# A mixture-of-experts stage run tile by tile in place of turns of three tiles

## The edit

There are 47 tiles, the most that 4096 slots in 16 groups can fill, and they are worked one behind another: TensorE transposes the next gathered tile and the gated result of the tile before, forms gate and up of this tile and the down product of the tile before. The loop turns over four tiles; the buffers of the stages are two in place of three, those of the gathered rows four. A tile's expert is read once and the register kept for the down product, save at the first tile of a turn, where the tile before is read again. The gathers take their indices straight from the table of indices, without a copy of one column first, and are written out as 47 separate instructions. On VectorE the unpacking of bits stands between the gates of the first eight tiles, and in the 32 tiles after those each gate is followed by one pick or one add. Five experts' weights were loaded late, now four.

```diff
-SLOT_TILES = 48
+SLOT_TILES = 2 * B * C // P + EXPERTS - 1
 SLOTS = SLOT_TILES * P
-UNROLL = 3
-TURNS = SLOT_TILES // UNROLL
+UNROLL = 4
+TURNS = (SLOT_TILES + UNROLL - 1) // UNROLL
+LAST_TILES = SLOT_TILES - UNROLL * (TURNS - 1)
+OF_BUFFER = (SLOT_TILES + 1) // 2, SLOT_TILES // 2
+PICK_TURN = 2
...
-LATE_EXPERTS = 5
+LATE_EXPERTS = 4
...
         xg = [w2(T) for _ in range(UNROLL)]
-        xT = [w2(T) for _ in range(UNROLL)]
-        th2 = [w2(EI) for _ in range(UNROLL)]
-        act2 = [w2(EI) for _ in range(UNROLL)]
-        act2T = [w2(EI) for _ in range(UNROLL)]
-        ysb = [w2(T) for _ in range(UNROLL)]
+        xT = [w2(T) for _ in range(2)]
+        th2 = [w2(EI) for _ in range(2)]
+        act2 = [w2(EI) for _ in range(2)]
+        act2T = [w2(EI) for _ in range(2)]
+        ysb = [w2(T) for _ in range(2)]
...
-            def gather_slots(it):
-                for u in range(UNROLL):
-                    if later(it):
-                        pool.wait_ge(S_(f"gathered{u}"), 16 * it)
-                        pool.wait_ge(S_(f"turned{u}"), it)
-                    pool.tensor_copy(cols[:, u:u + 1], ids[:, bass.ds(UNROLL * it + u, 1)]).then_inc(S_(f"col_ready{u}"), 1)
-                    pool.wait_ge(S_(f"col_ready{u}"), 1)
-                    pool.sem_clear(S_(f"col_ready{u}"))
-                    pool.indirect_dma_start(out=xg[u], out_offset=None, in_=x2_rows,
-                                            in_offset=bass.IndirectOffsetOnAxis(ap=cols[:, u:u + 1], axis=0)
-                                            ).then_inc(S_(f"gathered{u}"), 16)
-
-            gather_slots(0)
+            def gather_slots(t):
+
+                n, u = divmod(t, UNROLL)
+                if n:
+                    pool.wait_ge(S_(f"gathered{u}"), 16 * n)
+                    pool.wait_ge(S_(f"turned{u % 2}"), 2 * (n - 1) + u // 2 + 1)
+                pool.indirect_dma_start(out=xg[u], out_offset=None, in_=x2_rows,
+                                        in_offset=bass.IndirectOffsetOnAxis(ap=ids[:, t:t + 1], axis=0)
+                                        ).then_inc(S_(f"gathered{u}"), 16)
+
+            for t in range(UNROLL):
+                gather_slots(t)
...
             add_ffn(TILES - 1)
-            with pool.Fori(1, TURNS) as it:
-                gather_slots(it)
-
-            for u in range(UNROLL):
-                pool.wait_ge(S_(f"y_stored{u}"), 16 * (TURNS))
-                pool.wait_ge(S_(f"dn_done{u}"), TURNS)
+            for t in range(UNROLL, SLOT_TILES):
+                gather_slots(t)
...
+                b, k = u % 2, 2 * it + u // 2
+                sc.wait_ge(S_(f"turned{b}"), k + 1)
+                sc.activation(xT[b], ps[:, b, :], ACT.Copy).then_inc(S_(f"xT_ready{b}"), 1)
+
+            def copy_act2(it, u):
+                b, k = u % 2, 2 * it + u // 2
+                sc.wait_ge(S_(f"act2_turned{b}"), k + 1)
+                sc.activation(act2T[b], ps[:, 2 + b, 0:EI], ACT.Copy).then_inc(S_(f"act2T_ready{b}"), 1)
+
+            def copy_y(it, u):
+                b, k = u % 2, 2 * it + u // 2
+                sc.wait_ge(S_(f"dn_done{b}"), k + 1)
+                if later(it) or u >= 2:
+                    sc.wait_ge(S_(f"y_stored{b}"), 16 * k)
+                sc.activation(ysb[b], ps[:, 4 + u, :], ACT.Copy).then_inc(S_(f"ysb_ready{b}"), 1)
+
+            def expert_turn(it, tiles=UNROLL):
+
+                for u in range(tiles):
+                    before = (it, u - 1) if u else (it - 1, UNROLL - 1)
+                    b, k = u % 2, 2 * it + u // 2
+                    if u + 1 < tiles:
+                        copy_xT(it, u + 1)
+                    elif tiles == UNROLL:
+                        copy_xT(it + 1, 0)
+                    if later(it) or u:
+                        copy_act2(*before)
+                    sc.wait_ge(S_(f"gu_done{b}"), k + 1)
+                    sc.activation(th2[b], ps[:, 2 + b, 0:EI], ACT.Tanh, scale=0.5).then_inc(S_(f"th2_done{b}"), 1)
+                    if later(it) or u:
+                        copy_y(*before)
+
+            copy_xT(0, 0)
             expert_turn(0)
-            expert_turn(1)
-            with sc.Fori(2, TURNS) as it:
+            with sc.Fori(1, TURNS - 1) as it:
                 expert_turn(it)
-            copy_act2(TURNS - 1)
-            copy_y(TURNS - 1)
+            expert_turn(TURNS - 1, LAST_TILES)
+            copy_act2(TURNS - 1, LAST_TILES - 1)
+            copy_y(TURNS - 1, LAST_TILES - 1)
...
+            dve.wait_ge(s.down_done, TILES)
+            dve.wait_ge(s.ffn_added, TILES)
+
+            def gate_expert(it, u):
+                b, k = u % 2, 2 * it + u // 2
+                dve.wait_ge(S_(f"th2_done{b}"), k + 1)
+                dve.scalar_tensor_tensor(th2[b], th2[b], 1.0, ps[:, 2 + b, 0:EI], ALU.add, ALU.mult).then_inc(S_(f"act2_ready{b}"), 1)
+                dve.wait_ge(S_(f"act2_ready{b}"), 2 * k + 1)
+                dve.scalar_tensor_tensor(act2[b], th2[b], 0.5, ps[:, 2 + b, EI:2 * EI], ALU.mult, ALU.mult).then_inc(S_(f"act2_ready{b}"), 1)
+
+            def take_bits(shifts):
+                for sh in shifts:
+                    ins = dve.scalar_tensor_tensor(bits[:, :, :, sh].rearrange("p b m -> p (b m)"), words.rearrange("p b o w -> p (b o w)"), sh,
+                                                   low_bits.broadcast_to([P, 4 * 4 * 16]),
+                                                   ALU.logical_shift_right, ALU.bitwise_and)
+                return ins
...
+            gate_expert(0, 0)
...
+            take_bits(range(0, 3))
+            gate_expert(0, 2)
+            take_bits(range(3, 6))
+            gate_expert(0, 3)
+            link(take_bits(range(6, 8)))
+            gate_expert(1, 0)
+            join_bits(1)
+            join_bits(2)
+            gate_expert(1, 1)
+            join_bits(3)
+            gate_expert(1, 2)
...
+            def pick(c):
+                dve.wait_ge(s.added, c + 1)
+                dve.scalar_tensor_tensor(picked, code, codes[:, bass.ds(c, 1)],
+                                         lut[:, :, bass.ds(c, 1)].broadcast_to([P, 4, T]),
+                                         ALU.is_equal, ALU.mult).then_inc(s.picked_ready, 1)
+
+            def add_picked(c):
+                dve.wait_ge(s.picked_ready, c + 1)
+                dve.tensor_tensor(wl, wl, picked, ALU.add).then_inc(s.added, 1)
+
+            with dve.Fori(PICK_TURN, PICK_TURN + CODES // 2) as it:
                 for u in range(UNROLL):
...
+                    gate_expert(it, u)
...
+            for it in range(PICK_TURN + CODES // 2, TURNS):
+                for u in range(UNROLL if it < TURNS - 1 else LAST_TILES):
+                    gate_expert(it, u)
...
+            def turn_act2(it, u):
+                b, k = u % 2, 2 * it + u // 2
+                if later(it):
+                    pe.wait_ge(S_(f"ysb_ready{b}"), k - 1)
+                pe.wait_ge(S_(f"act2_ready{b}"), 2 * k + 2)
+                pe.transpose(ps[:, 2 + b, 0:EI], act2[b], ident[:, :]).then_inc(S_(f"act2_turned{b}"), 1)
+
+            def expert_of(it, u):
+                return pe.value_load(exp_id[0:1, bass.ds(UNROLL * it + u + 1, 1)], min_val=0, max_val=EXPERTS - 1)
+
+            def expert_gu(it, u, e):
+                b, k = u % 2, 2 * it + u // 2
+                pe.wait_ge(S_(f"xT_ready{b}"), k + 1)
+                for k in range(TC):
+                    ins = mm(ps[:, 2 + b, 0:2 * EI], xT[b][:, k * P:(k + 1) * P],
+                             w_gu[:, bass.ds(e, 1), k, :], k == 0, k == TC - 1)
+                ins.then_inc(S_(f"gu_done{b}"), 1)
+
+            def expert_down(it, u, e):
+                b, k = u % 2, 2 * it + u // 2
+                pe.wait_ge(S_(f"act2T_ready{b}"), k + 1)
+                mm(ps[:, 4 + u, :], act2T[b], w_dn[:, bass.ds(e, 1), :]).then_inc(S_(f"dn_done{b}"), 1)
+
+            def expert_turn(it, tiles=UNROLL):
+                old = None
+                for u in range(tiles):
+                    before = (it, u - 1) if u else (it - 1, UNROLL - 1)
+                    if u + 1 < tiles:
+                        turn_xg(it, u + 1)
+                    elif tiles == UNROLL:
+                        turn_xg(it + 1, 0)
+                    if later(it) or u:
+                        turn_act2(*before)
+                    e = expert_of(it, u)
+                    expert_gu(it, u, e)
+                    if later(it) or u:
+                        expert_down(*before, expert_of(*before) if u == 0 else old)
+                    old = e
+                return old
+
+            turn_xg(0, 0)
             pe.wait_ge(s.late_loaded, 16 * 2 * LATE_EXPERTS)
...
             expert_turn(0)
-            expert_turn(1)
-            with pe.Fori(2, TURNS) as it:
+            with pe.Fori(1, TURNS - 1) as it:
                 expert_turn(it)
-            turn_act2(TURNS - 1)
-            expert_down(TURNS - 1)
+            old = expert_turn(TURNS - 1, LAST_TILES)
```

(104 more changed lines are left out.)

## The computation

```python
# layer 0, feed-forward: 2048 rows, 2 of 16 experts each
probs = softmax(x2 @ gate_w.T)
topk_vals, topk_idx = top_k(probs, 2)
gu = einsum('th,eih->eti', x2, w_gate_up)   # 512 -> 2 * 128
g, u = split(gu, 2)
out_e = einsum('eti,ehi->eth', silu(g) * u, w_down)   # 128 -> 512
...
# layer 1, feed-forward
idx = idx | (qweight[p] >> shifts & 1) << p   # over 4 bit planes
y = x @ take_along_axis(lut4, idx, axis=1).T + bias
```

## Baseline

| | before |
|---|---|
| time, median of 3 runs | 974.11 us (973.58 to 974.61) |
| profiled execution, its own time | 976.56 us |
| its span | 974.7 us |
| busy, share of the span: TensorE (PE) | 88% |
| VectorE (DVE) | 77% |
| ScalarE (ACT) | 27% |
| GpSimd (POOL) | 27% |
| mean granted TensorE clock | 0.961 |

### Its profile

The page is one execution under the profiler, slowest core; times in us unless marked ns, Lnnn a source line. Parts: engine busy times, 40 slices in busy tenths (PEclk is TensorE's granted clock), DMA queues, the critical chain, the costliest instruction groups (busy, mean ns, idle before and its releaser), DMA issues.

```text
span 974.7 us, 21062 instructions
## 1 busy us (share of the span) xinstructions
PE 860.3 (88%) x7920; PEld 548.1 (56%) x7921; DVE 753.9 (77%) x1080; ACT 262.8 (27%) x473; POOL 259.0 (27%) x347
## 2 busy tenths in 40 slices
PE   4779999999999999999999868999999668899996
PEld 1455666466556556664665556666666354555552
DVE  5778888888888898888888776565555468888873
ACT  1111212112111212121121103444444324454452
POOL 2011011111111110111111215565555134544421
PEclk9779999999999999999999978999999969999999
DMA  6011011101110110000000053444543322332310
GB/s 228 3 64 66 24 43 65 65 0 65 65 54 11 65 65 22 11 32 32 0 22 11 2 187 112 150 129 150 162 140 129 135 76 87 90 113 88 97 43 33
DMA packets 32297, 71.46 MB, mean 73 GB/s; under 512 B 6161, under 2 KB 6289, under 8 KB 32017
## 3 DMA queue, kind: packets, MB, share of 16 engines
q1 hardware_dynamic: 25568, 50.15, 14.7%
q0 software_dynamic: 6400, 20.98, 7.8%
q10 hardware_dynamic: 304, 0.01, 0.0%
HBM read 50.14 MB, written 20.97 MB: 73 GB/s over the span
## 4 chain that ended last, share of the span: by engine, by line
PE 56%; DVE 22%; issue 8%; POOL 7%; DMA 4%; ACT 2%; DVEq 1%; POOLq 0%; SPq 0%; ACTq 0%
PE ps L1113 52%; DVE w_exp L772 4%; PE ps L1117 4%; DVE w_exp L742 3%; DVE stats L703 2%; DMA work<-x_rows,cols 2%; DVE X L1017 2%; POOL rstd L403 2%; POOL work L475 2%; POOL veps L400 2%; DVE X L782 1%; DVE X L778 1%; POOL cols L472 1%; DVE work L720 1%; ACT w_exp L675 1%
## 5 line engine op out<-in xcount | busy, mean ns | idle before, releaser
L1113 PE MATMUL ps<-w_exp,work 128*32 128x256 f32 (+1 forms) x1504 | 207.1, 411 | 14.8 <-DVE w_exp L742 8.2
L772 DVE TENSOR_TENSOR w_exp<-ps,work 128x1024 f32<-128x1024 f32 x128 | 152.8, 1218 | 31.3 <-PE ps L1113 31.2
L1113 PEld LDWEIGHTS ps<-w_exp,work 128*32 128x32 f32 (+1 forms) x1504 | 114.9, 137 | 101.6 <-issue 44.7
L1113 PE MATMUL ps<-w_exp,w_att 64*64 64x256 f32 (+1 forms) x2080 | 143.9, 390 | 11.5 <-ACT w_exp L675 11.5
L742 DVE TENSOR_TENSOR w_exp<-work 128x1024 f32<-128x1024 f32 (+1 forms) x96 | 146.5, 1569 | 4.9 <-ACT work L540 4.9
L1113 PEld LDWEIGHTS ps<-work,w_shared 128*128 128x128 f32 x1024 | 119.7, 196 | 13.1 <-issue 13.1
L1113 PE MATMUL ps<-work,w_shared 128*128 128x128 f32 x1024 | 125.9, 282 | 0.0
L400 POOL TENSOR_SCALAR veps<-mv 128x1 f32<-128x1 f32 x64 | 26.0, 406 | 352.1 <-DVE mv L708 352.1
L1113 PE MATMUL ps<-work 32*128 32x256 f32 (+1 forms) x1152 | 92.5, 392 | 29.2 <-DVE w_exp L772 24.0
L1113 PEld LDWEIGHTS ps<-w_exp,w_att 64*64 64x64 f32 (+1 forms) x2080 | 78.1, 135 | 59.1 <-issue 21.9
L1113 PEld LDWEIGHTS ps<-work 32*128 32x128 f32 (+1 forms) x1152 | 64.7, 189 | 72.3 <-issue 68.1
(11 more groups left out here) (149 smaller groups left out, 1026.9 us busy)
## 6 DMA issues: line engine op xcount, KB each, us to landing
y_slots<-work SPq DMA_DIRECT2D x48, 256.0 KB, 2.8
ctx_t<-in_ctx SPq DMA_DIRECT2D x32, 256.0 KB, 2.6
w_exp<-in_w_gu SPq DMA_DIRECT2D x16, 512.0 KB, 3.8
X<-in_x SPq DMA_DIRECT2D x16, 256.0 KB, 4.0
w_exp<-in_w_dn SPq DMA_DIRECT2D x16, 256.0 KB, 4.4
x_rows<-work SPq DMA_DIRECT2D x16, 256.0 KB, 2.0
out<-w_exp SPq DMA_DIRECT2D x16, 256.0 KB, 2.0
w_shared<-in_w_sgu SPq DMA_DIRECT2D x1, 2048.0 KB, 8.7
```

The source lines that it names most:

```text
L772: dve.tensor_tensor(half_slot(n).rearrange("p (w c t) -> p c w t", w=GW, c=4), ps[:, bank:bank + 2, :].rearrange("p b (h w t) -> p (b h) w ...
L1113: return pe.matmul(out, lhsT, rhs, start=start, stop=stop, **kw)
```

## A guess before measuring

TensorE was taken to pace the expert stage. One tile less (3.6 us), 46 steps at 0.23 less (10.6), start (2) and end (1.5) gave 17.7, of which 17 was taken: 957 us, 80% range 951 to 964.

## On the chip

Change in run time: +0.93%.

The changed kernel takes 983.34 us (median of 4 runs, 980.38 to 984.13) against 973.85 us for the kernel before in the same comparison (median of 4, 972.88 to 974.61). The ratio is 1.0093, 95% interval 1.0074 to 1.0112: slower by 9.5 us, where 957 us was forecast.

What follows compares the result with a forecast made beforehand.

Steps and rivals of the forecast that it cites:

- with 0.11 for hand-overs and the one read left, 3.35: Expert stage, TensorE: bare tile estimated at 3.24 us, plus 0.11 for hand-overs and one register read, 3.35 against 3.58 before.
- the 17 forecast: Whole kernel: savings from one tile less, shorter steps, start and end total 17.7 us, of which 17 was taken.
- One tile less, 47 in place of 48: Expert stage: one tile fewer to work, worth 3.6 us.
- The activation is hidden behind a down product and four transposes: Expert stage: 1.18 us from gate-and-up's end to the gated result's transpose, covered by 1.38 us of TensorE work.
- VectorE's steps for layer 1's weight fit between the gates: VectorE, each tile: gate about 0.65 us plus one unpacking step of 2.34 make 3.0, under the 3.35 tile.
- The way to a slower kernel that was named: Tanh ending just after a 2.34 us step begins delays gate and TensorE some 0.7 us in 32 tiles; slower 0.05.
- Late gathers vanish: Expert stage: gathers issued four ahead have some 13 us, so the late ones should vanish.
- The stage's first product 2 us earlier: Stage start: only one tile turned before the first product and the 1.81 us third-gather wait gone, worth 2 us.
- its drain (the work behind the last product) 1.5 us shorter: Stage end: one tile drains in place of three, saving about 1.5 us of the 13.96 before.

## Looking back

### Why the prediction was wrong

The forecast was 957 us; the kernel took 983.34 us, 9.5 us more than before (ratio 1.0093, interval 1.0074 to 1.0112).

*The main cause.* Each tile's expert is read into a register of TensorE directly behind the transpose that waits for the tile before's gated result. The read's load began 0.05 to 0.31 us after the end of that gate in every tile, and never ahead of it. So every tile runs gate-and-up, Tanh, gate, transpose, read, gate-and-up one behind another: 2.02 us from the product's start to the Tanh, 0.93 to the gate's end, 0.06 to the transpose's weight load, 0.95 from there to the next product, together 3.96. That is the measured step of 3.95 us a tile, against 3.58 before. With the read alone moved in front of that transpose, or to the head of the tile, the step was 3.20 us in both, and the times were 949.00 and 947.73 us, 0.975 and 0.976 of the kernel before. With a second read in the same place the time was 1.043 of it, 0.65 us more a tile. With no read, each place in the turn using a fixed expert's weights, it was 946.12 us.

*The step that failed: "with 0.11 for hand-overs and the one read left, 3.35".* The forecast put 3.24 us for a tile's products and transposes and 0.11 on top for hand-overs between engines and the register read. The 3.24 was nearly right: 3.16 was measured with no reads (589.94 to 735.08 in 46 steps) and 3.20 with the reads hidden. The read was priced by the old order, where a down product with its read took 1.07 us in place of 0.86. There five of the six reads of a turn stood between products that were ready, whose 0.86 or 1.73 us ran while the read was under way. The sixth, behind transposes that wait for a gather, showed even then: TensorE idled 0.37 us on "issue" ahead of the first product at 593.57 and 0.38 at 754.70, once in three tiles. The new order has fewer reads, but puts one in every tile behind a wait, where nearly all of it shows. The term came to 0.71 instead of 0.11. The 0.60 us more in 46 steps are 27.6 us; added to 957 they make 984.6, against 983.3 measured. The rest of the sum holds: with the read at the head of the tile the step was 3.20, which is 0.15 under the forecast and worth 6.9 us more in 46 steps than the 17 forecast, together 23.9; measured were 23.7 (971.41 less 947.73).

*One tile less, 47 in place of 48.* Right: 47 tiles ran. At 3.95 us a tile, 47 take 185.7 us, against 171.8 for 48 at 3.58.

*The activation is hidden behind a down product and four transposes.* Right as far as it went: the gate ended at 745.69, as those transposes were ending. But it was argued from TensorE's busy time alone. What stands behind the wait in program order was not looked at: the read began only when the gated result had come, so the time of the activation lay on the chain although TensorE did not idle for it.

*VectorE's steps for layer 1's weight fit between the gates.* Right: in the changed kernel VectorE idled for 0.9 us or more ahead of each gate among its picks and adds. In the last tiles, without any of them, the step was still 3.96 us. The way to a slower kernel that was named, a Tanh that ends just after such a step has begun, did not happen; the kernel became slower in another way.

*Late gathers vanish.* Right: no wait for a gather shows on TensorE in the stage.

*The stage's first product 2 us earlier, its drain (the work behind the last product) 1.5 us shorter.* Right: TensorE's first product came 1.4 us behind its first transposes in place of 3.9, the wait of 1.81 us for a gather had gone, and 5.60 us passed from the last product's start to the end of the last copy. Beyond the tiles at their steps, the drain was 3.2 us before and 1.6 after.

### What to carry to other kernels

A register read is not cheap or dear by itself: put it where the engine still has ready work ahead of it, and never behind an instruction that waits for another engine's result. When tiles are pipelined one behind another, walk one step of the engine's program in order from the last wait to the next long product, and add the latency of everything that stands between; a sum of busy times does not see it. A price read off an old order holds only where the neighbours of the instruction stay the same.

### What the runs showed of the hardware

- A second read of one expert number into a register of TensorE added 0.65 us to a step where it stood behind a wait; one read cost 0.03 us where ready work was queued ahead of it.
- A read in program order behind a transpose that waits for VectorE did not begin ahead of it: its load started 0.05 to 0.31 us after the gate's end in every tile. With the read at the head of the tile it started 1.6 us ahead of the gate's end in a middle tile (708.27 against 709.86 us).
- The time that a read costs is not all shown as idle time: the gap ahead of the product was 0.56 us in the mean (23.9 us in 43 gaps), but the step fell by 0.75 when the read was moved, since its first part lies under the transpose.
- GpSimd's gather instructions stretch beside VectorE's picks. In the changed kernel's timeline one took 2.03 us while a pick of 2.35 us ran, and 0.95 once the picks were over:

```profile
741.76 2.35 DVE L1027 SCALAR_TENSOR_TENSOR w_shared<-w_shared,work 128x2048 f32<-128x2048 f32 x1
...
742.91 2.03 POOL L483 DMA_INDIRECT work<-x_rows,work  x1 [2.19 <-PE ps L1152]
...
750.76 0.95 POOL L483 DMA_INDIRECT work<-x_rows,work  x1 [2.05 <-PE ps L1152]
```

The gather ended 0.83 us after the pick did. All 32 that ran beside a pick or an add took 1.91 to 2.08 us, and the 14 that ran beside no long VectorE operation 0.95 to 1.38. With four tiles gathered ahead this cost nothing here. The Trainium skill's page "SBUF — State Buffer", section "SBUF: two separate sides", describes a port pair that VectorE and GpSimd lock against each other for a whole instruction; the durations fit that, though no run here took the picks away alone.
